# Non-local stage, pass 1: value products spread between score rows, scores on three PSUM tiles for 37 rows, copies reassigned

**Profiler page.** One profiled execution on the slowest core, in us unless ns is written; L12 is line 12 of the kernel. 1 busy time (PEld: TensorE's weight loads), 2 busy tenths in 40 slices (PEclk: granted clock), 3 DMA queues, 4 the chain that ended last, 5 costly groups with the idle time before them and its releaser, 6 DMA issues. The chain is left out here.

```text
span 1271.9 us, 36743 instructions
## 1 busy us (share of the span) xinstructions
PE 1164.0 (92%) x15984; PEld 868.3 (68%) x15984; DVE 762.9 (60%) x1402; ACT 625.0 (49%) x1191; POOL 241.9 (19%) x232
## 2 busy tenths in 40 slices
PE   8999997998887799999879999999999999978776
PEld 5333335876776678777757778777877889866454
DVE  2994115766754577777745656565655655556572
ACT  2997763433677444444444443444344444442361
POOL 3200001760498422222231000000100000003000
PEclk9666998999999799999989999999999999989998
DMA  5910000000000012221127300000000000042002
GB/s 118 130 12 1 1 2 2 5 2 1 2 2 1 24 43 56 55 52 41 30 59 172 76 2 3 10 10 2 2 13 7 2 3 2 2 88 47 1 1 67
DMA packets 63644, 36.40 MB, mean 29 GB/s; under 512 B 31325, under 2 KB 62109, under 8 KB 63485
## 3 DMA queue, kind: packets, MB, share of 16 engines
q1 hardware_dynamic: 63101, 32.99, 12.6%
q10 hardware_dynamic: 384, 1.07, 0.4%
HBM read 22.38 MB, written 2.21 MB: 19 GB/s over the span
## 5 line engine op out<-in xcount | busy, mean ns | idle before, releaser
L1239 PE MATMUL sp_y<-hankel,sp_ut 128*64 128x256 f16 (+1 forms) x1536 | 138.0, 272 | 0.0
L1235 PE MATMUL sp_y<-hankel,sp_late 128*64 128x258 f16 (+1 forms) x1024 | 110.8, 273 | 0.5 <-DMA sp_late<-sp_ut 0.5
L1223 PE MATMUL sp_y<-hankel,sp_ut 128*64 128x512 f16 x768 | 110.8, 380 | 0.0
L1387 DVE TENSOR_TENSOR sp_sums_lo<-sp_y,sp_sums_hi 128x512 bf16<-128x512 f32 x128 | 85.2, 687 | 42.5 <-ACT sp_sums_hi L1351 42.2
L1223 PE MATMUL sp_y<-hankel_sum,sp_ut 128*64 128x512 f16 x768 | 110.6, 380 | 0.0
L1239 PEld LDWEIGHTS sp_y<-hankel,sp_ut 128*64 128x64 f16 x1536 | 96.7, 109 | 0.2
L1351 ACT CAST sp_sums_hi<-sp_y 128x512 f16<-128x512 f32 x128 | 71.8, 588 | 48.8 <-PE sp_y L1239 48.0
L1360 ACT CAST sp_sums_hi<-sp_whole 128x512 f16<-128x512 f32 x64 | 42.9, 671 | 101.4 <-DVE sp_whole L1393 101.4
L1235 PEld LDWEIGHTS sp_y<-hankel,sp_late 128*64 128x64 f16 x1024 | 71.5, 109 | 28.0 <-DMA sp_late<-sp_ut 0.9
L1304 PE MATMUL sp_o<-sp_sums_hi,mix 128*64 128x128 f16 (+2 forms) x1024 | 87.9, 272 | 1.0 <-DVE sp_sums_lo L1396 1.0
L1393 DVE TENSOR_TENSOR sp_whole<-sp_y,sp_shared 128x512 f32<-128x512 f32 x64 | 44.2, 691 | 70.6 <-PE sp_y L1239 70.6
(11 more groups left out here) (384 smaller groups left out, 2786.2 us busy)
## 6 DMA issues: line engine op xcount, KB each, us to landing
hankel<-phi_rows SPq DMA_DIRECT2D x32, 160.0 KB, 3.1
hankel_sum<-phi_rows SPq DMA_DIRECT2D x32, 128.2 KB, 3.3
win_xt<-normed SPq DMA_DIRECT2D x64, 56.0 KB, 2.0
ex_w<-in_L_ffn_weight SPq DMA_DIRECT2D x1, 2080.0 KB
m_plus<-in_L_ffn_M_phi_plus SPq DMA_DIRECT2D x2, 1024.0 KB, 14.0
m_minus<-in_L_ffn_M_phi_minus SPq DMA_DIRECT2D x2, 1024.0 KB, 16.3
sp_late<-sp_ut SPq DMA_DIRECT2D x32, 64.0 KB, 2.1
out<-x SPq DMA_DIRECT2D x8, 256.0 KB, 3.8
```

The source lines that it names most:

```text
L1223: mm = nc.tensor.matmul(out[HALF[a], :, :], ut[g % 2][:, hu, b, s, a, :], table[:, hf, 2 * j:2 * j + 2, lo + 1 - a:lo + 1 - a + SPAN], sta ...
L1235: nc.tensor.matmul(out[HALF[a], :, 0:P + a], late[g % 2][:, piece, b, s, a, :], m.hankel[:, 0, some, 1 - a:CORNER], start=opens and piece ...
L1239: mm = nc.tensor.matmul(out[HALF[a], :, P + a:SPAN], ut[g % 2][:, hu, b, s, a, :], m.hankel[:, hf, some, CORNER:CORNER + P - a], start=Fal ...
L1387: nc.vector.tensor_tensor(summed(sums_lo, b, r), by_parity(y_ps[r]), summed(sums_hi, b, r), ALU.subtract).then_inc(y_c[r], 1)
```

**Timings so far.**

| | us |
|---|---|
| median of 3 executions | 1279.37 (1277.97 to 1285.25) |
| the profiled execution's own time | 1273.63 |
| its span in the profile | 1271.9 |
| TensorE busy | 1164.0 (92%) |
| VectorE busy | 762.9 (60%) |
| ScalarE busy | 625.0 (49%) |
| row maxima, VectorE, 64 of them | 73.8 busy, 1.218 each |
| exp with sum, ScalarE, 64 of them | 71.3 busy, 1.114 each |
| near products of the scores, TensorE, 128 instructions | 70.9 busy, 0.982 each |
| far products of the scores, TensorE, 128 instructions | 70.9 busy, 0.982 each |

**Reference program.**

```python
xf = x.reshape(B, C, H * W)                       # B 8, C 64, H*W 1024
theta = jnp.einsum('kc,bcn->bkn', w_theta, xf)    # 32 channels
phi = jnp.einsum('kc,bcn->bkn', w_phi, xf)
g = jnp.einsum('kc,bcn->bkn', w_g, xf)            # the "values"
attn = jax.nn.softmax(jnp.einsum('bkn,bkm->bnm', theta, phi), axis=-1)
y = jnp.einsum('bnm,bkm->bkn', attn, g)
out = jnp.einsum('ck,bkn->bcn', w_last, y).reshape(B, C, H, W) + x
```

**Change tried.** The value products are issued two at a time behind the even rows 2 to 16 (first quad) and 20 to 34 (second quad), and all go into PSUM tile 3. Rows 0 to 36 of the scores go around tiles 0, 1 and 2; from row 37 on they go around all four. The values are copied out in four copies of half a tile: the first of each quad by ScalarE ahead of its exp of rows 17 and 35, the second by VectorE ahead of its maximum of rows 18 and 36. The copy of phi of the second quad goes from VectorE to ScalarE. Row n now waits for the exp of the last row that used its tile.

```diff
+        ON_THREE = 37
+        VALUES = [(half, g, k) for half in range(2) for g in range(2) for k in range(NB)]
+        VALUES_AT = {n: VALUES[n - 2:n] for n in range(2, NB * 2 + 1, 2)}
+        VALUES_AT.update({n: VALUES[n - 4:n - 2] for n in range(NB * 2 + 4, NB * 4 + 3, 2)})
+        slot_of = [n % 3 if n < ON_THREE else (n + 2) % 4 for n in range(ROWS)]
+        TAKEN_ACT, TAKEN_DVE = {NB * 2 + 1: 0, NB * 4 + 3: 1}, {NB * 2 + 2: 0, NB * 4 + 4: 1}
+        def take_values(copy, half, g):
+            return copy(vt[:, :, half * QUAD + 2 * g:half * QUAD + 2 * g + 2, :].rearrange("p k a c -> p k (a c)"),
+                        ps[3][:, g * BANK:(g + 1) * BANK].rearrange("p (k c) -> p k c", k=NB))
...
-                def values():
-                    pe.wait_ge(q_act, 3)
-                    pe.wait_ge(q_dve, 5)
-                    for half in range(2):
-                        for g in (2 * half, 2 * half + 1):
-                            for k in range(NB):
-                                mm = nc.tensor.matmul(ps[2 + half][:, (g % 2) * BANK + k * C:(g % 2) * BANK + (k + 1) * C], m.x[:, g, k * P:(k + 1) * P],
-                                                      proj[:, 2, :, :].rearrange("p a k -> p (a k)"), start=True, stop=True)
+                def value(half, g, k):
+                    if (g, k) == (0, 0):
+                        if half:
+                            pe.wait_ge(v_c, 2)
+                        else:
+                            pe.wait_ge(q_act, 4)
+                    mm = nc.tensor.matmul(ps[3][:, g * BANK + k * C:g * BANK + (k + 1) * C], m.x[:, 2 * half + g, k * P:(k + 1) * P],
+                                          proj[:, 2, :, :].rearrange("p a k -> p (a k)"), start=True, stop=True)
+                    if (g, k) == (1, NB - 1):
                         mm.then_inc(v_ok, 1)
...
+                    if user_before(n) is not None:
+                        pe.wait_ge(ex_ok, user_before(n) + 1)
...
-                score(0)
-                values()
-                for s in range(1, PAIRED):
-                    score(s)
+                for n in range(ROWS):
+                    score(n)
+                    for what in VALUES_AT.get(n, ()):
+                        value(*what)
...
+                act.wait_ge(q_ok, 4)
+                nc.scalar.copy(phi[1], ps[3][:, :]).then_inc(q_act, 1)
...
-                dve.wait_ge(q_ok, 4)
-                nc.vector.tensor_copy(phi[1], ps[3][:, :]).then_inc(q_dve, 1)
...
-                    if n == 2:
-                        dve.wait_ge(v_ok, 2)
-                        nc.vector.tensor_copy(vt[:, :, QUAD:B, :].rearrange("p k (g a) c -> p k g (a c)", g=2), ps[3][:, :].rearrange("p (g k c) -> p k g c", g=2, k=NB)).then_inc(v_c, 1)
+                    if n in TAKEN_DVE:
+                        dve.wait_ge(v_ok, TAKEN_DVE[n] + 1)
+                        take_values(nc.vector.tensor_copy, TAKEN_DVE[n], 1).then_inc(v_c, 1)
```

More of the change, by code:

```diff
@@ L152, in rows_of, with slot, user_before @@
             return slice(im * CB, (im + 1) * CB)
-        def slots(s):
-            n = s + 1 if s else 0
-            return ps[2 * (n % 2)], ps[2 * (n % 2) + 1]
+        ON_THREE = 37
[7 more added lines that the diff above has]
+                        ps[3][:, g * BANK:(g + 1) * BANK].rearrange("p (k c) -> p k c", k=NB))
+        def slot(n):
+            return ps[slot_of[n]]
+        def user_before(n):
+            return max((e for e in range(n) if slot_of[e] == slot_of[n]), default=None)
         TURN_AT = {2: 0, 6: 1}
@@ L168, in _ @@
                 nc.gpsimd.memset(pieces[:, :, :, :, :], 0.0).then_inc(cleared, 1)
-                pool.wait_ge(q_act, 3)
-                pool.wait_ge(q_dve, 5)
+                pool.wait_ge(q_act, 4)
                 for g in range(2):
@@ L216, in values, with score @@
                         mm.then_inc(v_ok, 1)
-                def score(s):
-                    q, k, pair = s // (2 * NB), s // 2 % NB, s % 2
-                    if s == 0:
+                def score(n):
+                    q, k, im = n // (NB * QUAD), n // QUAD % NB, n % QUAD
+                    if n == 0:
                         pe.wait_ge(q_act, 2)
                         pe.wait_ge(q_dve, 4)
[L223 to L227, removed]
-                        pe.wait_ge(q_pool, 4)
[L229 to L234, removed]
@@ new lines, in score @@
+                    elif n == 2:
+                        pe.wait_ge(q_act, 3)
+                    elif n == ON_THREE:
+                        pe.wait_ge(v_c, 4)
+                    if n == ROWS // NQ:
+                        pe.wait_ge(q_pool, 4)
+                    if user_before(n) is not None:
+                        pe.wait_ge(ex_ok, user_before(n) + 1)
+                    nc.tensor.matmul(slot(n)[:, 0:BANK], theta[q][rows_of(im), k * P:(k + 1) * P], phi[q][rows_of(im), 0:BANK], start=True, stop=True)
@@ L236, in turn_shift @@
+                    far = rows_of((im + 2) % QUAD)
+                    nc.tensor.matmul(slot(n)[:, BANK:T], theta_b[far, q, k * P:(k + 1) * P], phi_b[far, q, :], start=True, stop=True).then_inc(s_ok, 1)
                 def turn_shift(q, c, out):
@@ L346, in _ @@
                 nc.scalar.copy(theta[1], ps[2][:, :]).then_inc(q_act, 1)
+                act.wait_ge(q_ok, 4)
+                nc.scalar.copy(phi[1], ps[3][:, :]).then_inc(q_act, 1)
                 for n in range(ROWS):
-                    s, j = n // 2, n % 2
+                    j = n % 2
                     q, k, im = n // (NB * QUAD), n // QUAD % NB, n % QUAD
-                    if n == 2:
-                        act.wait_ge(v_ok, 1)
-                        nc.scalar.copy(vt[:, :, 0:QUAD, :].rearrange("p k (g a) c -> p k g (a c)", g=2), ps[2][:, :].rearrange("p (g k c) -> p k g c", g=2, k=NB)).then_inc(v_c, 1)
+                    if n in TAKEN_ACT:
+                        act.wait_ge(v_ok, TAKEN_ACT[n] + 1)
+                        take_values(nc.scalar.copy, TAKEN_ACT[n], 0).then_inc(v_c, 1)
                     act.wait_ge(mx_ok, n + 1)
@@ L355, in _ @@
                         act.wait_ge(ex_ok, n - 1)
-                    nc.scalar.activation(spent[j][:, :], slots(s)[j][:, :], ACT.Exp, bias=nmax[:, q, k, im:im + 1],
+                    nc.scalar.activation(spent[j][:, :], slot(n)[:, :], ACT.Exp, bias=nmax[:, q, k, im:im + 1],
                                          accum_out=rsum[:, q, k, im:im + 1]).then_inc(ex_ok, 1)
@@ L398, in _ @@
                 for n in range(ROWS):
-                    s, j = n // 2, n % 2
                     q, k, im = n // (NB * QUAD), n // QUAD % NB, n % QUAD
-                    if n == 2:
-                        dve.wait_ge(v_ok, 2)
-                        nc.vector.tensor_copy(vt[:, :, QUAD:B, :].rearrange("p k (g a) c -> p k g (a c)", g=2), ps[3][:, :].rearrange("p (g k c) -> p k g c", g=2, k=NB)).then_inc(v_c, 1)
+                    if n in TAKEN_DVE:
+                        dve.wait_ge(v_ok, TAKEN_DVE[n] + 1)
+                        take_values(nc.vector.tensor_copy, TAKEN_DVE[n], 1).then_inc(v_c, 1)
                     dve.wait_ge(s_ok, n + 1)
-                    nc.vector.tensor_reduce(nmax[:, q, k, im:im + 1], slots(s)[j][:, :], axis=AX.X, op=ALU.max, negate=True).then_inc(mx_ok, 1)
+                    nc.vector.tensor_reduce(nmax[:, q, k, im:im + 1], slot(n)[:, :], axis=AX.X, op=ALU.max, negate=True).then_inc(mx_ok, 1)
                     if n == ROWS // NQ + 1:
```

**Effect.** The edit cost 2.0% of the run time.

| | before | after |
|---|---|---|
| median, us | 1278.67 (4 executions) | 1300.93 (4 executions) |
| after / before | | 1.0195, 95% interval 1.0158 to 1.0233 |
| span of the profiled execution | 1271.9 | 1296.4 |
| its mean granted clock | 0.946 | 0.927 |
| first maximum of pass 1 starts | 22.56 | 22.47 |

What follows compares the result with a forecast made beforehand. Pass 1 was taken as bound by VectorE's row maxima, 1.15 us each. About 5.2 us won, against 7 to 9 lost at half clock and 2 more at full, was put at about 3 us slower: 1282, range 1273 to 1292.

Steps and rivals of the forecast that it cites:

- the tile's round: Pass 1, rows 2 to 36: products, maximum, exp and sum hold a tile 4.64 us at half clock, about 3.65 at full.
- the share of the rows that run at TensorE's half clock: Pass 1, 35 three-tile rows: a third to a half, 12 to 17, run at half clock, losing 7 to 9 us.
- the price of the pairs of value products: Pass 1, three-tile rows: pairs prevent overlap with the row ahead, giving 1.27 us per row at full clock, 1.75 at half.
- At best about 5.2 us are won at the start: Start of pass 1: VectorE's 5.25 us idle time during the 64 value products leaves the path, winning about 5.2 us.
- Three tiles give 1.22 us per row at the full clock and 1.55 at the half: Pass 1, rows without pairs: the tile's round shared by three tiles, against 1.16 us on four at half clock.
- the prediction's own loss of 0.55 us: Pass 1, three-tile rows with value pairs: each row at the half clock loses about 0.55 us.
- The sum: Whole kernel: 5.2 us won against 7 to 9 lost at half clock and 2 at full; about 3 us slower, 1282.
- The way to the other side: Pass 1: spread value products keep TensorE at full clock, three tiles hold 1.15 us pace; 1274 us, no separate chance given.

**Why the prediction was wrong.**

The prediction was 1282 us, 3 us slower than before, in a range of 1273 to 1292; measured were 1300.93 against 1278.67, a ratio of 1.0195. The direction held, and so did the tile's round as the limit of the rows. The step that failed is the share of the rows that run at TensorE's half clock; the price of the pairs of value products was also too small.

The main cause of the outcome: with three PSUM tiles in place of four, the time from a row's first product over its maximum to the end of its exp (4.64 us at TensorE's half clock) is shared by three rows, and the pairs of value products stand in series with it. Nearly all of these rows ran at the half clock. A row takes 1.92 us there, where VectorE's maximum needs about 1.15. Pass 1 became 21.3 us longer; VectorE's idle time in it grew from 5.5 to 25.1 us. Three experiments show the parts:

- With 35 rows on three tiles in the kernel before, and nothing else, rows at the half clock took 1.55 us, pass 1 took 12.1 us more in the profiled execution, and the kernel took 1292.65 us against 1276.34 (medians).
- With the changed kernel's value products in two blocks in place of pairs, rows at the same clock took 1.55, so the pairs are the other 0.37.
- With the f32 products of the scores cut to bf16, 0.6 us a row in place of 2.1, and nothing else altered, VectorE was busy 98% of the time on three tiles with pairs, still at the half clock, and the kernel took 1276.06 us against 1275.09.

Step by step:

- At best about 5.2 us are won at the start, where VectorE waits for the block of value products. This held, and a little more was won: the wait of 5.25 us is gone, and row 3's maximum starts about 6.3 us sooner.
- Three tiles give 1.22 us per row at the full clock and 1.55 at the half. Both held: 3.68 us for three rows at the full clock, 37.20 for 24 rows at the half, in the kernel with the three tiles alone.
- With the value pairs, 1.75 us per row at the half clock. This was too small: measured 1.92. I added the pair only as lost overlap. In the trace four rows cost one round (4.64), plus one whole row (2.0), plus one pair (1.05): the pair waits until the row ahead is through, and that row itself waited for its tile. The changed kernel's trace shows a pair starting at 43.46, where the products of the row that started at 41.46 end, while two score rows without a pair between them overlap. The Trainium skill, page "TensorEngine Tiling (Array Packing)", section "Key Properties", says that a change of tiling mode drains TensorE. The trace agrees with that, since the scores use 32 rows of the array and the value products all of it.
- A third to a half of these rows (12 to 17 of 35) run at the half clock, as before. This is the step that failed, and in two ways. The trace of the kernel before already has 21 of these rows at the half clock, from 36 to 60 us, so "as before" was read too low. And in the changed kernel 33 of them ran there: the granted clock fell to 0.50 (1.2 GHz) at 26 us and stayed there to the end of pass 1. By the prediction's own loss of 0.55 us for a row at the half clock, 35 rows there would have been 19 us lost and, with 5.2 won, 14 net; with the measured loss, 1.96 - 1.18 = 0.78 per row, it is 27.5 lost, 6.3 won, 21.2 net. So about 11 of the 19 us by which the forecast fell short are the clock's share, and most of the rest is the size of the loss per row. I took the share of the clock from a kernel whose TensorE did other work in these rows.
- The sum. Its own terms, 7 to 9 us and 2 more lost against 5.2 won, give 4 to 6 us slower, and "about 3" was below them.
- The way to the other side, that spread value products keep the clock up and three tiles then hold VectorE's pace, did not come about. Its first half is seen elsewhere: with the same pairs put between the rows on four tiles the clock stayed at 1.00 for 31 rows in a row. On three tiles with the pairs it fell.

What sets the clock stays open, and how much of the loss is the clock's is in part an estimate. At the full clock three tiles without pairs took 1.23 per row, 0.1 above the 1.13 of VectorE's pace. What rows with pairs take at the full clock on three tiles for long was not measured: by the same chain a round of 3.7 (three times 1.23), a row of 1.1 and a pair of 0.6 would be 5.4 us for four rows, 1.35 each. By that estimate 35 rows would lose 6 us against the kernel before's 1.18, about what the start wins, so most of the loss needs the half clock. Two things about the clock are shown. In the changed kernel it fell at 26 us, 1 us after TensorE had stood idle for 1.12 us. With that gap filled by repeated products it fell all the same, at about 34 us, with TensorE busy for 8.84 of the 9 us before. The Trainium skill, page "TensorE: Matmul & The Clock Gate", section "What's actually happening", says that the throttled state is the default and that activity releases it. The rows here bear that out only in part: with the three tiles alone the clock stayed at 0.50 for a stretch in which the profile has TensorE busy for 37.20 of 37.20 us.

**What to carry to other kernels.**

A PSUM tile that is given up is paid for by the whole round, from the first product to the moment the tile is free again: divide the round by the number of tiles, at both levels of TensorE's clock, and compare it with the pace of the bounding engine before taking one away. Here, at the half clock, four tiles gave 1.16 us, just the pace of VectorE's maxima, so there was nothing to spare. The share of rows at the half clock was 21 of 35 before the change and 33 of 35 after it, and no run here tells what sets it, so the range of a forecast should reach from none of the rows at the half clock to all of them. Work for the whole array that is put between products on parts of it is not free filler either: at the half clock on three tiles it cost 0.37 us per row, since the row ahead of it must finish.

**What the runs showed of the hardware that was not expected.**

- The same pairs of 128x64 f32 products went with opposite clocks: on four tiles 31 rows at 1.00, with TensorE busy 34.65 of 35.16 us; on three tiles all rows from the fifth on at 0.50. Why is not shown.
- The clock fell with next to no idle time: with the gap ahead of row 3 filled, from 1.00 to 0.50 at about 34 us, TensorE busy for 8.84 of the 9 us before.
- TensorE at the half clock hardly held VectorE back on four tiles: 1.16 us per row at 0.50, and 1.13 at 1.00.
- With bf16 products in the kernel before, VectorE's rows took 1.13 us (32 in 36.28) though the clock was at 0.50 for all but the first 3 us: the half clock is felt only through the longer f32 products.
- The clock came back to 1.00 in the middle of pass 1 of the kernel before (60 to 74 us), with no change in the instructions at that place in the code.
